# Attention and mixture-of-experts kernel: a later start for the second expert's weight loads, and 40 warm-up matmuls for 24

### What is the reference?

```python
def _L0_xattn_ref(x, weight):
    xq = quant_dequant_act_1x128(x)              # fp8 grid, blocks of 128
    wq = quant_dequant_weight_128x128(weight)
    return jnp.einsum('emk,enk->emn', xq, wq)

def _L0_ffn_ref(x, Wr, Wg, Wu, Wd):
    probs = jax.nn.softmax(x @ Wr, axis=-1)
    topk_w, topk_idx = jax.lax.top_k(probs, 2)
    topk_w = topk_w / jnp.sum(topk_w, axis=-1, keepdims=True)
    output = jnp.zeros_like(x)
    for i in range(8):
        sel = topk_idx == i
        w_i = jnp.sum(topk_w * sel.astype(x.dtype), axis=-1, keepdims=True)
        h = jax.nn.silu(x @ Wg[i]) * (x @ Wu[i])
        output = output + w_i * (h @ Wd[i])
    return output

x = x + _L0_xattn_ref(_layernorm(x), ctx_2048)
x = x + _L0_ffn_ref(_layernorm(x), Wr, Wg, Wu, Wd)
```

### What was edited?

GpSimd waits for `rows_ready` to be 1 (the first rows normalised) before it issues expert 1's first two loads, and there are 40 warm-up matmuls in place of 24.

```diff
-WARM_UP = 24
+WARM_UP = 40
...
             scatter(3, 0)
             scatter(3, 1)
+
+            pool.wait_ge(rows_ready, 1)
             wait_alone(pool, w_first_two, 1)
             load_weights(1, 0, 0)
             wait_alone(pool, w_ready, 1)
             load_weights(1, 1, 1)
             pool.wait_ge(mix_ready, 1)
             split_weights(1, 0, 1, 0, 1)
```

### What does the profiler show before the change?

How to read it: one execution, slowest core, us unless ns; L and a number is a source line. 1 busy time by engine, 2 the same in 40 slices (tenths; PEclk the granted TensorE clock), 3 DMA queues, 4 the chain that set the end, 5 groups by cost and what they waited for, 6 DMA issues and landing times.

```text
span 540.2 us, 8335 instructions
## 1 busy us (share of the span) xinstructions
PE 456.9 (85%) x2166; PEld 351.5 (65%) x2167; DVE 237.6 (44%) x432; ACT 213.2 (39%) x441; POOL 232.0 (43%) x149
## 2 busy tenths in 40 slices
PE   2089998999827999999999999999999999999400
PEld 1054654665615788888888888888888888888300
DVE  6999999987634212222222222121222222222575
ACT  1688998962304323323232333233332323232100
POOL 2000003376730960384591880483690293046173
PEclk9999998988775999999999999999999999999955
DMA  8646201234591251235154353255163141248189
GB/s 299 246 135 215 79 1 50 108 116 181 229 357 45 98 206 68 78 135 202 53 214 136 109 165 126 67 177 173 45 223 122 61 134 59 59 133 267 59 280 331
DMA packets 31824, 78.92 MB, mean 146 GB/s; under 512 B 3776, under 2 KB 3776, under 8 KB 31808
## 3 DMA queue, kind: packets, MB, share of 16 engines
q0 software_dynamic: 11648, 42.08, 22.6%
q1 hardware_dynamic: 19584, 35.59, 19.6%
q10 hardware_dynamic: 576, 1.07, 0.6%
HBM read 51.81 MB, written 26.91 MB: 146 GB/s over the span
## 4 chain that ended last, share of the span: by engine, by line
PE 71%; DVE 14%; DMA 5%; issue 4%; POOL 3%; ACT 1%; DVEq 0%; POOLq 0%; SPq 0%; ACTq 0%
PE ps L1310 38%; PE ps L1323 18%; PE ps L1142 6%; PE ps L1295 3%; PE ps L1331 3%; DVE stats L783 2%; PE ps L1169 2%; DMA grouped<-x,slot_i 1%; DVE xn L752 1%; DMA x<-in_x_dram 1%; DVE xn L754 1%; DMA rows<-grouped 1%; POOL grouped L375 1%; DVE x L802 1%; DVE cmaxp L730 1%
## 5 line engine op out<-in xcount | busy, mean ns | idle before, releaser
L1310 PE MATMUL ps<-wsplit,rT 128*128 x864 | 212.7, 402 | 2.3 <-DVE rT L1040 2.3
L1310 PEld LDWEIGHTS ps<-wsplit,rT 128*128 128x128 f32 x864 | 161.6, 190 | 39.0 <-issue 2.6
L1323 PE MATMUL ps<-wsplit,hT 128*128 x432 | 109.2, 402 | 1.6 <-DVE hT L1050 1.6
L360 POOL TENSOR_TENSOR wsplit<-wraw,wsplit 128x2048 fp32r<-128x2048 f32 x22 | 101.3, 4606 | 1.8
L358 POOL TENSOR_SCALAR wsplit<-wraw 128x2048 fp32r<-128x2048 f32 x22 | 42.3, 1921 | 135.4 <-PE ps L1323 107.1
L1046 DVE TENSOR_TENSOR hid<-ps,sg 128x512 f32<-128x512 f32 x36 | 24.9, 692 | 150.9 <-PE ps L1310 150.9
L1323 PEld LDWEIGHTS ps<-wsplit,hT 128*128 128x128 f32 x432 | 78.5, 188 | 17.9 <-issue 1.9
L375 POOL DMA_INDIRECT grouped<-x,slot_i x32 | 34.8, 1087 | 86.8 <-DVE x L817 76.0
L1050 DVE TENSOR_TENSOR hT<-ps,hT 128x512 fp32r<-128x512 f32 x36 | 24.9, 693 | 93.8 <-ACT hT L652 93.8
L1142 PE MATMUL ps<-cT,xT 128*128 128x512 f32 x128 | 63.9, 648 | 0.9 <-ACT xT L505 0.9
L643 ACT ACTIVATE rT<-ps 128x512 fp32r<-128x512 f32 x37 | 22.2, 599 | 96.3 <-PE ps L1295 96.3
(11 more groups left out here) (157 smaller groups left out, 448.5 us busy)
## 6 DMA issues: line engine op xcount, KB each, us to landing
rows<-grouped SPq DMA_DIRECT2D x37, 260.0 KB, 2.7
results<-yt SPq DMA_DIRECT2D x36, 256.0 KB, 2.0
wraw<-in_L_ffn_Wg_dram POOLq DMA_DIRECT2D x8, 1024.0 KB, 5.8
wraw<-in_L_ffn_Wu_dram POOLq DMA_DIRECT2D x8, 1024.0 KB, 5.8
wraw<-in_L_ffn_Wd_dram POOLq DMA_DIRECT2D x8, 1024.0 KB, 5.9
x<-in_x_dram SPq DMA_DIRECT2D x8, 512.0 KB, 9.2
out_dram<-x SPq DMA_DIRECT2D x16, 256.0 KB, 4.2
results<-zero SPq DMA_DIRECT2D x1, 2304.0 KB, 11.3
```

The costliest lines, as they stand in the source:

```text
L360: nc.gpsimd.tensor_tensor(low, wraw[:, stage, :, :], high.bitcast(F32), ALU.subtract).then_inc((w_split, w_first_two, w_ready)[m], 1)
L1310: last = nc.tensor.matmul(bank[:, :], rT[:, xp, k, :], wsplit[:, ds(slot_, 1), m, wp, k, :], start=(n == 0), stop=(n == 3 * KC - 1))
L1323: last = nc.tensor.matmul(ps_y[:, :], hT[:, hp, k, :], wsplit[:, ds(slot_, 1), 2, wp, k, :], start=(n == 0), stop=(n == 3 * KC - 1))
```

### How long did it take before?

| what | value |
|---|---|
| median of 3 runs (all) | 540.04 us (541.61, 537.4, 540.04) |
| the profiled execution's own time, and its span | 541.94 us, 540.2 us |
| TensorE busy (matmuls), share of the span | 456.9 us, 85% |
| VectorE, ScalarE, GpSimd busy | 237.6, 213.2, 232.0 us |
| chain that ended last, by engine | PE 71%, DVE 14%, DMA 5%, issue 4%, POOL 3%, ACT 1% |
| `rows<-grouped`, 37 loads of 260 KB, median from issue to landing | 2.7 us |
| loads of expert 1's gate and up weights, issued at 151.44 and 153.42 us | 1024 KB each, 8.8 and 10.0 us to landing |
| last down matmuls of expert 0 (tile 4) end, and the next split into its slot starts | 224.4, 224.83 us |
| last split of expert 1's weights ends | 197.2 us |
| wait of GpSimd before that next split | 26.23 us |

### What happened to the run time?

New time over old: 0.9947, so faster.

The changed kernel took 538.91 us (median of 22 runs, 535.64 to 540.57) against 541.36 us of the kernel before (22 runs, 537.4 to 545.35): a ratio of 0.9947, 95% interval 0.9928 to 0.9966. That is 2.45 us by the medians and 2.9 us by the ratio. The profiled execution took 539.21 us, its span is 537.6 us; before these were 541.94 and 540.2 us.

What follows compares the result with a forecast made beforehand. The prediction took the DMA chain of last scatter and first rows' load, with TensorE idle, as the bound; 3.2 us from the load and 1 us from the scatter gave 4.2 us, for 535.7 us, range 532 to 539 us.

Steps and rivals of the forecast that it cites:

- this load falls by 3.2 us: Between attention stage and first tile: the first rows' load falls from 5.95 us to near the 2.7 us median.
- The last scatter: Before the first rows' load: 7.42 us, to gain 1 us, since at most 0.5 MB of weights went out before it landed.
- The clock: Ahead of the first tile: falls near 159.6 us, `gate_up(0)` starts near 163 us, so the tile most likely takes 8.48 us.
- The bonus of 2.6 to 3 us: At the first tile: rows early enough to keep the clock win 2.6 to 3 us more, for 532.8 us; about one in four.
- The delayed loads cost nothing: Expert 1's splits on GpSimd end at 197 us, while the slot of expert 0 frees only at 224 us.
- The way to end slower: Pads alone set the first rows' landing; expert 1's loads collide with second rows, delaying first gate product 2 us: 542 us.

### Why was the prediction right, and where it was not?

**What made the kernel faster.** The wait took 2 MB of weight traffic out of the way of the first rows' load, on the path on which TensorE stands idle: the load took 2.61 us in place of 5.95 us, and with the wait alone, without the extra matmuls, the kernel took 537.46 us against 541.57 us, while with the 40 matmuls alone it took 542.54 us. The forecast that this load falls by 3.2 us, to 2.7 us, was right: it fell by 3.34 us. With only half of the weight traffic held back the load took 3.44 us.

**The last scatter was given 1 us of gain and lost 0.4 to 0.9 us.** This is the mis-sized term. The forecast put its 7.42 us down to bandwidth and took the weights' share of it off; in two traces of the changed kernel it took 8.29 and 7.78 us. Counted from the start of the warm-up, the wait by itself did let it land sooner, by 0.46 us (12.65 in place of 13.11 us). But the 16 extra matmuls were taken to be free, since TensorE is idle there, and they are not: with them the landing came at 13.96 and 13.48 us, and 16 KB of code were fetched amid the scatters, which without them were fetched after the landing. With 16 extra matmuls of only 8 columns, hardly any work, the fetch was there too and the landing as late (14.42 us); with the 40 matmuls as a loop of ten it was not there and the landing as early as with 24 (12.78 us). So it is the added instructions and not TensorE's work. Across all pairs of traces the delay is 0.7 to 1.8 us. How the fetch delays the landing is inferred from the traffic: one DMA engine carries it, ends later than the others, and the scatter is not done before it. For a semaphore that waits for the slowest of 16 engines the Trainium skill has the rule, "DMA: Bandwidth & Descriptors", section "Why a DMA increments its semaphore by 16 and not by 1": a DMA runs on up to 16 engines that finish independently, and only the full count means that all has landed. The trace agrees: in the changed kernel the DMA share from 155 to 156 us is 0.07, about one engine of 16, and the landing comes at 157.07 us; with 24 matmuls the share in that microsecond is 0.01, and the landing comes at 155.78 us.

**The sum.** Forecast: 3.2 us for the rows' load and 1 us for the last scatter, 4.2 us. In the two traces: 3.34 - 0.87 for the two DMA steps, and 0.72 us from the first tile. In executions of like clock the changed kernel was 2.9 us faster (539.42 against 542.31 us), with the wait and 24 matmuls 3.5 us (538.77 us). The two DMA steps with 24 give 0.46 + 3.25 = 3.7 us. The measured 538.91 us lies only 0.1 us inside the range, whose upper end is 539 us, and that is partly luck. Of the 3.2 us by which the forecast of 535.7 us missed, 1.3 us come from the starting point (the kernel before took 541.36 us over 22 runs, its first three had given 540.04), and 1.9 us from the gain: 4.3 us lie between 540.04 and 535.7, 2.45 us were measured.

**The clock.** The forecast was that the clock falls about 4 us after the last warm-up matmul, near 159.6 us, ahead of the first tile near 163 us, so that the tile is cold. It fell near 158.1 us, 3.4 us after the matmuls' end, the tile started at 164.15 us and took 7.76 us (8.14 us in a second trace; 8.31 and 8.60 us with the wait and 24 matmuls). So the first tile gained some tenths, since the clock rose about 4.2 us after its start in place of 5.8; the forecast had it at 8.48 us. The bonus of 2.6 to 3 us that the prediction gave one chance in four would not have come even with the clock kept. With 70 warm-up matmuls the first tile took 5.86 us and the kernel 538.47 us: the first gate product waited on VectorE for the weights with which each row's two experts are mixed, TensorE waited for it, the clock fell, and the second tile took 8.61 us. These mixing weights are ready about 7 us behind the first tile's start, whatever the tile's speed, and the prediction did not follow that chain.

**The delayed loads cost nothing**, as forecast: GpSimd ended expert 1's splits at 194.0 us and then waited 25.26 us for TensorE to free the slot. The steady tiles kept their rhythm, with a gain of 4.11 us at the second tile and 4.14 us at the last eviction.

**The way to end slower did not come.** It said that the blocks of zeros alone set the landing and that expert 1's loads, now later, collide with the second rows and hold up the first gate product by 2 us. The loads were issued at 161.96 and 162.77 us, and the second rows were normalised from 164.68 us, 0.53 us behind the start of the first tile, in place of 0.41 us before. The last step of the mixing weights started 6.83 us behind it, in place of 6.69 us, and was over before the tile ended. The collision cost about 0.1 us, and not on the longest path.

### What carries over to other kernels?

A transfer that nobody needs yet should not be issued just ahead of a short one that the longest path waits for; hold it until the short one has landed, wherever its own user has slack (here 25 us). Before paying for a warm clock, follow the path behind the part that it speeds up: if another engine's chain ends only a little earlier, the gain is lost and the clock with it. And filler instructions are not free on an idle engine: count what their code adds to the DMA engines at that moment, or write them as a loop, which removed the fetch here in the one trace of it.

### What did the runs show of the hardware that was not expected?

Code fetches take part in the DMA traffic, and where one falls depends on how many instructions the program has: with 16 or more added in front of the first tile, a fetch came at 146.9 to 149.9 us that otherwise came at 161.3 to 168.1 us. A 16 KB packet of the code queue took 0.9 to 1.6 us of one engine; where it lay amid the scatters, the last landing came 0.7 to 1.8 us later.

The mean clock of an execution tells in which of two histories it ran. In seven traces the granted clock fell to half for 6.8 us about 117 to 125 us from the start, in the attention stage (first line, the wait with 24); in three it did not (second line, the loop of 40):

```profile
116.00:126.00 10.00, 10.00 (x39) 6.67 (x40) 6.29 (x18) 2.24 (x6) 6.37 (x7) 0.66 0.64 249
```
```profile
116.00:126.00 10.00, 9.78 (x68) 7.19 (x68) 8.71 (x28) 4.43 (x10) 7.01 (x8) 1.00 0.72 261
```

The warm-up then starts at 142.3 to 144.6 us, or at 140.7 to 141.9 us. With the wait alone, 7 executions with a mean clock of 0.942 to 0.945 took 537.4 to 539.7 us and 5 with 0.950 to 0.952 took 533.6 to 535.6 us: some 4 us between them, more than the change is worth. That the executions without a trace followed the same two histories is inferred from their clocks: 6.8 us at half clock lower the mean over some 537 us by 0.006, which is about the distance between the groups. The Trainium skill, "TensorE: Matmul & The Clock Gate", section "Part 1: The HAM clock gate", says that the gate's observation runs freely and does not reset when a kernel starts, so that the point of a rise or fall varies from run to run. The mean clocks are in keeping with it, since one program has executions in both groups, but no two traces here show one program in both histories. What makes the fall in one and not in the other was not tried.
